# Two layers of graph attention on one core: layer 0's transposed operands kept in SBUF instead of going through DRAM

## The chip, the core and the metric

The kernel runs on one core of one Trainium2 chip. The metric is device time in microseconds (us) of one launch; less is better. A time is the median of several launches.

## The reference

There are 8 graphs of 2048 nodes with 128 features (`x`, f32) and an int32 adjacency matrix per graph. Its entries are 0 or 1, with ones on the diagonal. Layer 0, per graph:

```python
scores = leaky_relu(einsum('bnd,bmd->bnm', x * a_0, x), 0.2)
alpha  = softmax(where(adj == 1, scores, -9e15), axis=-1)   # kinds 2..4 do not occur with these inputs
x1     = layernorm(x + einsum('bnm,bmd->bnd', alpha, x))
```

Layer 1 is masked four-head attention on `x1`, with graph 0's mask for all graphs, then a residual and a layernorm:

```python
mask = where(adj[0] == 0, -1e9, 0);  q, k, v = split(x1 @ w_in.T + b_in)      # 4 heads of 32
out  = layernorm(x1 + softmax(q @ k.T / sqrt(32) + mask) @ v @ w_out.T + b_out)
```

## The kernel before

Work goes in tiles of 128 rows: 16 per graph, 128 (`TILES`) per layer. `layer0_single` does layer 0, `layer1` does layer 1 afterwards; a general `layer0` in between is skipped with these inputs. Every engine has its own stream of instructions, written out by hand, ordered by semaphores. All DMAs are issued by SP, in the order written, each behind its waits.

**A step of layer 0** (tile i) on TensorE (`step`, line 557): `score(i + 2)` in two halves of 1024 columns, each 6 matmuls 128x512 (three products of f32r high and low parts: high·high, low·high, high·low); 16 transposes of the probabilities (`turn`, four groups), each group copied from PSUM by ScalarE (L621); `turn_x` (L475), one transpose of a later tile of x; `turn_x1` (L527), `project` (L534, L536) for tile i-1; `values` (L520), the product with x. VectorE does, in this order, `norm(i-1)` (L747 to L758), `masked_max(i+2)` (L721) around `finish_norm(i-1)` (L764) and `copy_x(i)` (L703), then `copy_x1t`, `negate`, `leak(i+2)` (L741), `v_bias(i-1)`, and in graph 0 `make_mask1(i+3)` (L710). ScalarE turns int32 `adj` into a bf16 additive mask (`make_mask`, L616), takes the exponentials (L628) and copies. GpSimd splits things into high and low parts.

**The way of x.** The transposed x and the a-scaled transposed x, each as two f32r parts, are four "parts" per tile. For a later tile (20 tiles ahead, `LEAD`) SP loads `x_in` (L317), TensorE turns it, VectorE copies it to `xf`, GpSimd makes the four parts in `prep` (`split`, L402 to L408), SP stores them in DRAM (`store_prep`, L230, 256 KB a tile). From there SP loads the scaled parts of one tile into `q` (`load_q`, L248, 128 KB, three tiles ahead) and, in the last eight steps of a graph, the unscaled parts of the next graph into `xt` (`load_xt`, L263, four of 512 KB). Another 64 KB per tile bring the residual rows (`x_res`, L313). The first 20 tiles are prepared at the start in five "lots" of four (`turn_lot`, `read_lot`, `cast_lot`, `lower_lot`, `split_lot`, `store_lot`).

**Layer 1's mask** is made in graph 0: VectorE reads the int32 `adj` tile again (`make_mask1`, L710) and SP stores the 512 KB (L276). There, the load of a new `adj` tile into one of two buffers waits for both readers:

```python
def load_adj(i, p):
    if not (static(i) and i < 2):
        sp.wait_ge(mask_done, i - 1)
    if static(i) and 2 <= i < NT + 2:
        sp.wait_ge(mask1_done, i - 1)      # L236
    sp.dma_start(adj[p][:], row(adj_tiles, i)).then_inc(adj_loaded[p], 16)
```

**Loops.** TensorE: per graph a hardware loop (`Fori`) over pairs of tiles and the last two tiles written out; graphs 1 to 6 in an outer `Fori` of three turns of two graphs, so that the outer body holds 8 written-out tiles. Layer 1's TensorE has the same form (L1897). VectorE's first 16 tiles are written out, the rest is one loop of two tiles; GpSimd and ScalarE loop over two tiles.

Of the kernel before, what the change touches and what calls it, by code (L numbers as in the profile page):

```python
# [23 lines left out]
F32 = mybir.dt.float32  # L24
# [8 lines left out]
P = 128  # L33
NT = N // P
# [9 lines left out]
MASKED1 = -1.0e9  # L44
BEYOND = 1.0e30
# [30 lines left out]
def constants(nc, hold, io):  # L76
# [32 lines left out]
def layer0_single(nc, io, dram, c):  # L109

    with ExitStack() as hold:
# [12 lines left out]
        PARTS = 4  # L124
        LOT = BLOCKS
        LOTS = NT // LOT + 1

        LEAD = LOTS * LOT
        HELD = LOT
# [9 lines left out]
        lot_f = [sb(f"lot_f{j}", [D, LOT * P]) for j in range(LOTS - 1)]  # L139
        lot_q = [sb(f"lot_q{j}", [D, 2, LOT * P], F32R) for j in range(LOTS)]  # L140
        lot_x = sb("lot_x", [D, 2, LOT * P], F32R)
# [12 lines left out]
        x_res = pair(sb, "x_res", [P, D])  # L154
# [19 lines left out]
        x_loaded, q_loaded = pair(sem, "x_loaded"), pair(sem, "q_loaded")  # L174
        adj_loaded, res_loaded = pair(sem, "adj_loaded"), pair(sem, "res_loaded")
        graph_loaded = pair(sem, "graph_loaded")
        lot_loaded = [sem(f"lot_loaded{j}") for j in range(LOTS)]
        lot_stored = [sem(f"lot_stored{j}") for j in range(LOTS)]
# [3 lines left out]
        prep_stored, tail_stored = pair(sem, "prep_stored"), pair(sem, "tail_stored")  # L182
# [15 lines left out]
        lot_banks = [blocks[:, 0:BANK], blocks[:, BANK:2 * BANK], misc[:], av[:], av[:]]  # L198
# [11 lines left out]
        def xt_part(j, lo, hi):  # L210

            if static(j):
                return dram["xt"][j // NT, :, lo:hi, j % NT * P:j % NT * P + P]
            return dram["xt"][bass.ds(j // NT, 1), :, lo:hi, bass.ds((j % NT) * P, P)].rearrange("a d k n -> (a d) k n")

        with nc.Block() as block:
            @block.sync
            def _(sp):
                spares = [sp.alloc_register(f"l0_spare{k}") for k in range(3)]

                def ahead(*values):

                    for spare, value in zip(spares, values):
                        if not static(value):
                            sp.reg_mov(spare, sp.to_reg(value))
                    return [value if static(value) else spare for spare, value in zip(spares, values)]

                def store_prep(j, p):
                    sp.wait_ge(prep_done, j + (1 - LEAD))
                    sp.dma_start(xt_part(j, 0, PARTS), prep[p][:].bitcast(F32)).then_inc(prep_stored[p], 16)  # L230
# [8 lines left out]
                def load_q(i, p, n):  # L239

                    stored, read = ahead((n - LEAD // 2) * 16, (i - 1) * 2)
                    if static(i) and i < LEAD:
                        sp.wait_ge(lot_stored[i // LOT], 32 if i // LOT == LOTS - 1 else 16)
                    else:
                        sp.wait_ge(prep_stored[p], stored)
                    if not (static(i) and i < HELD + 2):
                        sp.wait_ge(scored, read)
                    sp.dma_start(q[p][:].bitcast(F32), xt_part(i, 2, PARTS)).then_inc(q_loaded[p], 16)  # L248

                def load_xt(b, buf, quarter):  # L250

                    stored, free = ahead(b * (NT // 2 * 16) + ((quarter + 1) * BLOCKS - LEAD) // 2 * 16, (b - 1) * (NT * 2))
                    if static(b) and b == 1 and quarter == 0:
                        sp.wait_ge(lot_stored[LOTS - 1], 32)
                    else:
                        sp.wait_ge(prep_stored[0], stored)
                        sp.wait_ge(prep_stored[1], stored)
                    if not (static(b) and b == 1):
                        sp.wait_ge(scored, free)
                    cols = slice(quarter * BANK, (quarter + 1) * BANK)  # L260
                    src = dram["xt"][b, :, 0:2, cols] if static(b) else \
                        dram["xt"][bass.ds(b, 1), :, 0:2, cols].rearrange("a d k n -> (a d) k n")
                    sp.dma_start(xt[buf][:, :, cols].bitcast(F32), src).then_inc(graph_loaded[buf], 16)  # L263

                def load_xv(b, buf, quarter):

                    if not (static(b) and b == 1):
                        sp.wait_ge(av_done, (b - 1) * (NT * GROUPS))
# [24 lines left out]
                def store_lot(j):  # L293
                    sp.wait_ge(lot_cast, j + 1)
                    sp.wait_ge(lot_rest, j)
                    b, at = divmod(j * LOT * P, N)
                    sp.dma_start(dram["xt"][b, :, 2:PARTS, at:at + LOT * P], lot_q[j][:].bitcast(F32)).then_inc(
                        lot_stored[j], 16)
                    if j == NT // LOT:
                        sp.wait_ge(lot_lo, LOTS)  # L300
                        sp.dma_start(dram["xt"][b, :, 0:2, at:at + LOT * P], lot_x[:].bitcast(F32)).then_inc(lot_stored[j], 16)

                def step(b, g, p):
# [5 lines left out]
                    if at is None or HELD - 1 <= at < TILES - 3:  # L309
                        load_q(i + 3, 1 - p, b * (NT // 2) + (g + 2 + p))  # L310
                    if at is None or at >= 2:
                        sp.wait_ge(y_done, i - 1)
                    sp.dma_start(x_res[p][:], row(x_tiles, i)).then_inc(res_loaded[p], 16)  # L313

                    if at is None or at >= 2:
                        sp.wait_ge(x_turned, i - 1)
                    sp.dma_start(x_in[p][:], row(x_tiles, (i + LEAD) % TILES)).then_inc(x_loaded[p], 16)  # L317
                    if at == 0:
                        store_mask1(1)
                        load_adj(3, 1)  # L320
                        store_mask1(2)
                    if at is None or at < TILES - 4:
                        load_adj(i + 4, p)
                    if at is not None and at + 2 < LOTS:
                        store_lot(at + 2)
                    if at != 0:
                        store_prep(i + (LEAD - 1), 1 - p)
                    if at is not None and 1 <= at < NT - 2:
                        store_mask1(at + 2)

                def graph(b, buf, last=False):

                    step(b, 0, 0)
                    step(b, 0, 1)

                    late = NT // 2 - 4
                    if static(b) and b == 0:
                        for g in range(1, late):
                            for p in range(2):
                                step(b, g, p)  # L340
                    else:
                        with sp.Fori(1, late) as g:
                            for p in range(2):
                                step(b, g, p)
                    for g in range(late, NT // 2):
                        for p in range(2):
                            step(b, g, p)
                            quarter = (g - late) * 2 + p - 1
                            if 0 <= quarter < GROUPS and not last:
                                load_xt(b + 1, 1 - buf, quarter)  # L350
# [3 lines left out]
                for j in range(NT // LOT):  # L354
# [21 lines left out]
                for p in range(2):  # L376
                    sp.wait_ge(tail_stored[p], TILES // 2 * TAIL_STORES * 16)
                    sp.wait_ge(x_loaded[p], TILES // 2 * 16)
                    sp.wait_ge(prep_stored[p], (TILES // 2 - p) * 16)
# [3 lines left out]
            def _(pool):  # L383
# [9 lines left out]
                def split(j, p):  # L393

                    copied, stored, before = ahead(j + 1, (j - p) * 8, j)
                    pool.wait_ge(c["made"], 2)
                    pool.wait_ge(x_copied, copied)
                    if not (static(j) and j < 2):
                        pool.wait_ge(prep_stored[p], stored)
                    if not (static(j) and j == 0):  # L400
# [3 lines left out]
                    pool.wait_ge(prep_f_done, j + 1)  # L404
# [1744 lines left out]
```

## Time and profile before

| | |
|---|---|
| median of 3 runs | 3259.98 us (3258.3 to 3264.72) |
| the profiled execution | 3261.83 us, of which the span from first to last instruction is 3260.0 us |
| layer 0 in that span | from 0 to 1207 us; layer 1 from 1223 us on |
| TensorE busy | 3163.2 us, 97% of the span |
| VectorE, ScalarE, GpSimd busy | 2706.7, 2709.1 and 671.1 us |
| DMA moved | 447.14 MB |

PE is TensorE's matmuls, PEld its weight loads, DVE VectorE, ACT ScalarE, POOL GpSimd, SPq the DMA issues of SP. The slices of the page are 81.5 us each; a digit is a busy share in tenths. PEclk 1.00 is 2.4 GHz. A number in brackets behind an instruction is the idle time of its engine before it, with what ended it. "x8" means that eight equal instructions were merged into the row. L numbers are lines of the kernel.

### The profile page before, as it was taken

To read this page: it belongs to the slowest core of one execution; us is meant where nothing else is said; L and a number is where in the kernel's file an instruction comes from. 1 tells how busy PE (TensorE), PEld (TensorE's weight loads), DVE (VectorE), ACT (ScalarE), POOL (GpSimd) and SP (SyncE) were. 2 spreads that over 40 slices of the span, in tenths; PEclk is the share of its full clock that TensorE was granted. 3 is DMA by queue.
4 is the path that set the end of the run, shared out by engine and by line. 5 is a ranking of instruction groups with operands and counts; after the bars stand their busy time and mean duration, and the time that the engine had idled before them with its cause. 6 is when DMAs were issued, how large, how long until landed. Compare 5 with 4: busy or idle time off the path is not lost.

```text
span 3260.0 us, 110725 instructions
## 1 busy us (share of the span) xinstructions
PE 3163.2 (97%) x35734; PEld 2803.3 (86%) x35734; DVE 2706.7 (83%) x6167; ACT 2709.1 (83%) x3857; POOL 671.1 (21%) x1551
## 2 busy tenths in 40 slices
PE   7999999999999978999999999999999999999999
PEld 6899999999999967888888888888888888888888
DVE  6877777777777747888888888888888888888888
ACT  5677777777777748999999998999998999999998
POOL 3544444444444430000000000000000000000000
PEclk8999999999999989999999999999999999999999
DMA  7989888888888744232232232132132132132211
GB/s 243 306 250 272 234 265 249 263 260 247 266 239 273 235 131 96 68 85 67 63 82 69 62 88 68 53 92 67 57 96 65 55 92 67 53 85 73 62 53 38
DMA packets 505297, 447.14 MB, mean 137 GB/s; under 512 B 52784, under 2 KB 461872, under 8 KB 488752
## 3 DMA queue, kind: packets, MB, share of 16 engines
q1 hardware_dynamic: 505136, 445.20, 46.7%
q8 instruction: 76, 1.25, 0.2%
q14 instruction: 85, 0.70, 0.1%
HBM read 325.19 MB, written 119.80 MB: 137 GB/s over the span
## 4 chain that ended last, share of the span: by engine, by line
PE 52%; issue 6%; DVE 3%; ACT 1%; SPq 1%; DVEq 0%; ACTq 0%; DMA 0%; POOLq 0%; POOL 0%
PE l_ring_ L1822 25%; PE l_scores_ L1801 13%; PE l_av_ L1839 11%; DVE l_t_ L1980 2%; PE l_ring_ L1853 2%; ACT l_pt_ L1930 1%; ACT l_t_ L1925 0%; DVE l_neg_max_ L1986 0%; SPq L1681 0%; PE l_ring_ L1847 0%; SPq L1674 0%; DVE l_normed_ L2035 0%; DVE l_part_max_ L1980 0%; ACTq L1929 0%; SPq L1701 0%
## 5 line engine op out<-in xcount | busy, mean ns | idle before, releaser
L1980 DVE CUSTOM_DVE_ANT_0 l_t_<-l_scores_,l_mask_ 128x1024 f32<-128x1024 f32 x1024 | 1226.0, 1221 | 123.6 <-PE l_scores_ L1801 36.2
L1822 PE MATMUL l_ring_<-c_ident,l_t_ 128*128 128x128 f32 x8192 | 1103.5, 275 | 8.1 <-issue 6.5
L1822 PEld LDWEIGHTS l_ring_<-c_ident,l_t_ 128*128 128x128 f32 x8192 | 949.9, 141 | 182.3 <-issue 35.5
L1925 ACT ACTIVATE l_t_<-l_t_,l_neg_max_ 128x2048 f32<-128x2048 f32 x512 | 1026.8, 2006 | 65.4 <-DVE l_neg_max_ L1986 57.0
L1930 ACT ACTIVATE l_pt_<-l_ring_ 128x512 f32<-128x512 f32 x1536 | 828.7, 592 | 135.8 <-PE l_ring_ L1822 128.1
L1801 PE MATMUL l_scores_<-l_keys_,l_q_ 96*128 96x512 f32 x2048 | 731.5, 439 | 23.4 <-DMA l_keys_<-kept_stacks 20.1
L520 PE MATMUL l_av_<-l_xv_,l_pt_ 128*128 128x128 f32 x4096 | 522.1, 276 | 0.0
L1839 PE MATMUL l_av_<-l_pt_,l_v_ 128*32 128x128 f32 x16384 | 500.2, 274 | 0.2 <-ACT l_pt_ L1930 0.2
L520 PEld LDWEIGHTS l_av_<-l_xv_,l_pt_ 128*128 128x128 f32 x4096 | 490.0, 193 | 0.1
L1839 PEld LDWEIGHTS l_av_<-l_pt_,l_v_ 128*32 128x32 f32 x16384 | 431.8, 110 | 58.8 <-issue 58.8
L621 ACT ACTIVATE l_pt_<-l_blocks_ 128x512 f32<-128x512 f32 x512 | 291.9, 596 | 189.4 <-PE l_blocks_ L508 189.4
L721 DVE CUSTOM_DVE_ANT_0 l_u_<-l_scores_,l_mask_ 128x1024 f32<-128x1024 f32 x256 | 313.5, 1225 | 123.0 <-PE l_scores_ L494 121.1
L1991 DVE COPY l_pt_<-l_ring_ 128x512 f32<-128x512 f32 x512 | 353.4, 690 | 74.5 <-PE l_ring_ L1822 58.6
L494 PE MATMUL l_scores_<-l_xt_,l_q_ 128*128 128x512 f32 x1488 | 406.6, 408 | 0.0
L1801 PEld LDWEIGHTS l_scores_<-l_keys_,l_q_ 96*128 96x128 f32 x2048 | 311.0, 192 | 31.3 <-issue 22.1
L1774 POOL TENSOR_TENSOR l_res_<-l_x_,c_b_out 128x128 f32<-128x128 f32 x128 | 58.3, 455 | 1273.4 <-DVE l_z_ L2017 1233.7
L741 DVE SCALAR_TENSOR_TENSOR l_t_<-l_u_ 128x2048 f32<-128x2048 f32 x128 | 294.8, 2303 | 23.8 <-PE l_blocks_ L508 10.9
L494 PEld LDWEIGHTS l_scores_<-l_xt_,l_q_ 128*128 128x128 f32 x1488 | 262.1, 189 | 43.9
L508 PE MATMUL l_blocks_<-c_ident,l_t_ 128*128 128x128 f32 x2048 | 288.7, 274 | 11.5 <-ACT l_pt_ L621 11.2
L508 PEld LDWEIGHTS l_blocks_<-c_ident,l_t_ 128*128 128x128 f32 x2048 | 245.4, 142 | 45.9 <-ACT l_pt_ L621 12.4
L616 ACT ACTIVATE l_mask_<-l_adj_,c_masked 128x2048 bf16<-128x2048 int32 x128 | 256.1, 2001 | 11.8 <-DMA l_adj_<-adj 11.8
L628 ACT ACTIVATE l_t_<-l_t_,l_neg_max_ 128x2048 f32<-128x2048 f32 x128 | 256.9, 2007 | 0.5 <-DVE l_t_ L741 0.5
(91 smaller groups left out, 2241.1 us busy)
## 6 DMA issues: line engine op xcount, KB each, us to landing
l_adj_<-adj SPq DMA_DIRECT2D x128, 1024.0 KB, 6.0
l_mask_<-kept_mask SPq DMA_DIRECT2D x128, 512.0 KB, 3.3
kept_stacks<-l_qk_ SPq DMA_DIRECT2D x384, 128.0 KB, 3.6
kept_xt<-l_prep_ SPq DMA_DIRECT2D x127, 256.0 KB, 6.1
l_q_<-kept_stacks SPq DMA_DIRECT2D x1536, 16.0 KB, 1.7
l_keys_<-kept_stacks SPq DMA_DIRECT2D x96, 256.0 KB, 4.3
kept_x1v<-l_x1v_ SPq DMA_DIRECT2D x128, 128.0 KB, 4.0
l_q_<-kept_xt SPq DMA_DIRECT2D x124, 128.0 KB, 2.3
```

The lines of the kernel that those rows point to most:

```text
L494: last = nc.tensor.matmul(scores[:, at:at + BANK], lot_q[0][:, q_part, i * P:(i + 1) * P] if held else q[p][:, q_part, :], xt[buf][:, x_pa ...
L508: last = nc.tensor.transpose(blocks[:, (g % 2) * BANK + k * P:(g % 2) * BANK + (k + 1) * P], t[p][:, m * P:(m + 1) * P], c["ident"][:])
L520: last = nc.tensor.matmul(av[:, 0:D], pt[:, m, :], xv[buf][:, m, :], start=(m == 0), stop=(m == NT - 1))
L721: nc.vector.tensor_tensor_reduce(out=u[:, cols], in0=scores[:, cols], in1=mask[p][:, cols], scale=1.0, scalar=-3.0e38, op0=ALU.add, op1=AL ...
L741: nc.vector.scalar_tensor_tensor(out=t[p][:], in0=u[:], scalar=LEAKY, in1=u[:], op0=ALU.mult, op1=ALU.max).then_inc(leaky_done, 1)
L1801: last = nc.tensor.matmul(scores[:, at:at + BANK], q[:, h, :], keys[buf][:, h, at:at + BANK], start=True, stop=True)
L1822: last = nc.tensor.transpose(bank(slot(h, g))[:, k * P:(k + 1) * P], t[:, h, m * P:(m + 1) * P], c["ident"][:])
L1839: last = nc.tensor.matmul(av[lanes, 0:P], v[:, m, lanes], pt[p][:, h, m, :], start=(m == 0), stop=(m == NT - 1))
L1925: nc.scalar.activation(t[:, h, :], t[:, h, :], ACT.Exp, bias=neg_max[:, h:h + 1], accum_out=row_sum[p][:, h:h + 1]).then_inc(prob_done, 1)
L1930: nc.scalar.activation(pt[p][:, h, g * BLOCKS:(g + 1) * BLOCKS, :].rearrange("p m n -> p (m n)"), bank(slot(h, g)), ACT.Copy).then_inc(pt_ ...
L1980: nc.vector.tensor_tensor_reduce(out=t[:, h, cols], in0=scores[:, cols], in1=mask[p][:, cols], scale=1.0, scalar=-3.0e38, op0=ALU.add, op1 ...
L1991: nc.vector.tensor_copy(pt[p][:, h, g * BLOCKS:(g + 1) * BLOCKS, :].rearrange("p m n -> p (m n)"), bank(slot(h, g))).then_inc(pt_dve, 1)
```

## The change

Four parts of a whole graph now stay in SBUF, in two buffers `xq` (current and next graph). GpSimd writes a tile's parts straight to their columns of the next graph's buffer, 18 tiles ahead; `score` reads both operands there. `store_prep`, `load_q`, `load_xt`, `x_res`, the fifth lot and `store_lot` are gone; the residual comes from `xv`. In the last graph there is no `x_in`, `turn_x`, `copy_x` and `split`. Layer 1's mask is made from the bf16 layer-0 mask, for which the masking constant is changed to one that bf16 holds exactly, so `load_adj` no longer waits for it (ScalarE's `make_mask` does, in graph 0). `make_mask1` now comes right behind `norm`. ScalarE's mask for tile 3 comes after the copies of step 0 instead of before. On TensorE, VectorE and GpSimd the 16 tiles of a graph are written out, with buffers and columns as constants; their outer `Fori` of three turns has a body of 32 tiles. Layer 1 is not changed.

```diff
+UNLINKED = -1.25 * 2.0 ** 55
...
-            pool.memset(c["masked0"][:], MASKED0)
+            pool.memset(c["masked0"][:], UNLINKED)
...
-        LOTS = NT // LOT + 1
-        LEAD = LOTS * LOT
+        LOTS = NT // LOT
+        LEAD = NT + 2
-        prep = pair(sb, "prep", [D, PARTS, P], F32R)
-        q = pair(sb, "q", [D, 2, P], F32R)
-        xt = pair(sb, "xt", [D, 2, N], F32R)
+        xq = pair(sb, "xq", [D, 4, N], F32R)
...
 SP: load_adj
-                    if static(i) and 2 <= i < NT + 2:
-                        sp.wait_ge(mask1_done, i - 1)
 SP: step
                         store_tail(i - LAG, (p - LAG) % 2)
-                        load_q(i + 3, 1 - p, b * (NT // 2) + (g + 2 + p))
-                    sp.dma_start(x_res[p][:], row(x_tiles, i)).then_inc(res_loaded[p], 16)
-                    sp.dma_start(x_in[p][:], row(x_tiles, (i + LEAD) % TILES)).then_inc(x_loaded[p], 16)
+                    if not last:
+                        load_x(i, p)
                         load_adj(i + 4, p)
-                        store_prep(i + (LEAD - 1), 1 - p)
-                    if at is not None and 1 <= at < NT - 2:
-                        store_mask1(at + 2)
+                    if at is not None and at + 1 < NT:
+                        store_mask1(at + 1)
 SP: before the first step
                 load_adj(0, 0)
-                sp.dma_start(t[1][:, 0:LOT * P].rearrange("p (t d) -> p t d", d=D),
-                             x_tiles[NT:NT + LOT].rearrange("t p d -> p t d")).then_inc(lot_loaded[-1], 16)
+                for p in range(2):
+                    load_x(p - 2, p)
+                load_adj(1, 1)
                 for name in ("w_qkv", "b_qk", "b_v", "w_out", "b_out"):
                     sp.dma_start(c[name][:], io[name]).then_inc(c["loaded"], 16)
-                load_adj(1, 1)
-                store_lot(1)
+                load_adj(2, 0)
+                load_adj(3, 1)
                 store_mask1(0)
-                load_adj(2, 0)
-                load_q(HELD, 0, 1)
-                load_q(HELD + 1, 1, 1)
 POOL: split
-                    pool.wait_ge(prep_stored[p], stored)
+                    if nt == 0 and not (static(b) and b == 1):
+                        pool.wait_ge(scored, read)
-                    nc.gpsimd.tensor_copy(prep[p][:, 0, :], xf[p][:])
+                    nc.gpsimd.tensor_copy(xq[buf][:, 0, cols], xf[p][:])
...
 PE: score
-                        pe.wait_ge(q_loaded[p], 16 * (n - HELD // 2))
-                        pe.wait_ge(graph_loaded[buf], (b + buf) * (2 * GROUPS * 8))
+                    elif nt == 0:
+                        pe.wait_ge(prep_done, (b - 1) * NT + (half + 1) * (NT // 2))
 PE: values
+                        if nt == 0 and not (static(b) and b == 0):
+                            pe.wait_ge(graph_loaded[buf], (b + buf) * (GROUPS * 8))
 PE: step
-                    turn_x(p, n)
+                    if not last:
+                        turn_x(i, p)
 PE, DVE, POOL: graph
-                    with pe.Fori(begin, NT // 2 - 1) as g:
-                        for p in range(2):
-                            step(b, buf, g, p, (b, buf))
-                    for p in range(2):
-                        step(b, buf, NT // 2 - 1, p, (b + 1, 1 - buf), end=last)
+                    for nt in range(NT):
+                        step(b, buf, nt, start=(static(b) and b == 0 and nt == 0), last=last)
 ACT: make_mask
+                    if static(i) and 2 <= i < NT + 2:
+                        act.wait_ge(mask1_done, i - 1)
 ACT: step
-                    if not (static(i) and i >= TILES - 3):
+                    if ahead and not start:
                         make_mask(i + 3, 1 - p, g + 2 + p)
...
+                    if ahead and start:
+                        make_mask(i + 3, 1 - p, g + 2 + p)
 DVE: make_mask1
-                    dve.wait_ge(adj_loaded[p], 16 * n)
+                    dve.wait_ge(mask_done, i + 1)
-                    nc.vector.tensor_scalar(mask1[p][:], adj[p][:], 0.0, MASKED1, ALU.is_equal,
+                    nc.vector.tensor_scalar(mask1[p][:], mask[p][:], UNLINKED, MASKED1, ALU.is_equal,
                                             ALU.mult).then_inc(mask1_done, 1)
 DVE: norm
-                    nc.vector.scalar_tensor_tensor(out=y[:], in0=av[:, 0:D], scalar=inv_sum[:], in1=x_res[p][:],
+                    nc.vector.scalar_tensor_tensor(out=y[:], in0=av[:, 0:D], scalar=inv_sum[:], in1=xv[buf][:, nt, :],
 DVE: step
...
+                    if static(b) and b == 0 and nt + 2 < NT:
+                        make_mask1(nt + 2, p)
                         masked_max(i + 2, p, 0)
```

## Rows read from the trace of the kernel before

**Rows 1.** The page's slices: PE busy and DMA engines busy, tenths, 40 slices.
```profile
PE   7999999999999978999999999999999999999999
DMA  7989888888888744232232232132132132132211
```
**Rows 2.** Windows: stretch, its length, busy us and instructions per engine, PEclk, DMA share, GB/s.
```profile
0.00:45.00 45.00, 25.05 (x109) 20.42 (x110) 25.85 (x33) 25.64 (x30) 11.77 (x23) 0.85 0.66 225
45.00:184.00 139.00, 129.47 (x947) 118.78 (x946) 113.36 (x238) 92.33 (x126) 67.64 (x139) 0.98 0.94 294
184.00:1183.00 999.00, 998.29 (x7551) 929.41 (x7550) 774.67 (x1776) 737.66 (x998) 452.95 (x1112) 1.00 0.83 250
...
1482.00:1989.00 507.00, 498.25 (x6765) 429.64 (x6763) 449.72 (x1034) 462.71 (x676) 32.63 (x65) 1.00 0.26 71
```
**Rows 3.** Timeline of 0 to 60 us: start, duration, engine, line, operation.
```profile
16.42 2.00 ACT L616 ACTIVATE l_mask_<-l_adj_,c_masked 128x2048 bf16<-128x2048 int32 x1 [1.88 <-DMA l_adj_<-adj]
...
17.07 2.29 DVE L741 SCALAR_TENSOR_TENSOR l_t_<-l_u_ 128x2048 f32<-128x2048 f32 x1
...
28.84 0.38 SPq L237 DMA_DIRECT2D l_adj_<-adj  x1
...
35.33 2.00 ACT L616 ACTIVATE l_mask_<-l_adj_,c_masked 128x2048 bf16<-128x2048 int32 x1 [9.61 <-DMA l_adj_<-adj]
...
37.86 1.12 PE L508 MATMUL l_blocks_<-c_ident,l_t_ 128*128 128x128 f32 x4 [11.25 <-ACT l_pt_ L621]
```
**Rows 4.** Waits of SP's DMA queue, 0 to 200 us: total, times, longest.
```profile
SPq L236 <- DVE l_mask_ L710: 36.4, 9, 12.3
```
**Rows 5.** Waits of PE, 0 to 200 us.
```profile
PE l_misc_ L475 <- DMA l_x_in_<-x: 9.4, 6, 3.2
```
**Rows 6.** Timeline of DVE: the `norm` product of tiles 0, 14 and 125.
```profile
45.12 0.35 DVE L751 SCALAR_TENSOR_TENSOR l_y_<-l_av_,l_inv_sum_,l_x_res_ 128x128 f32<-128x128 f32 x1
...
184.73 0.35 DVE L751 SCALAR_TENSOR_TENSOR l_y_<-l_av_,l_inv_sum_,l_x_res_ 128x128 f32<-128x128 f32 x1 [0.73 <-PE l_av_ L520]
...
1183.64 0.35 DVE L751 SCALAR_TENSOR_TENSOR l_y_<-l_av_,l_inv_sum_,l_x_res_ 128x128 f32<-128x128 f32 x1 [0.74 <-PE l_av_ L520]
```
**Rows 7.** Critical chain, its longest pieces: the two waits for nothing in layer 1.
```profile
1986.42 3.39 issue
...
2493.67 3.08 issue
```
**Rows 8.** Timeline of DVE, 95 to 114 us: making layer 1's mask.
```profile
103.16 1.22 DVE L710 TENSOR_SCALAR l_mask_<-l_adj_ 128x2048 bf16<-128x2048 int32 x1
```
**Rows 9.** Timelines of DVE and PE, 310 to 329 us: one step in steady state.
```profile
310.54 0.35 DVE L751 SCALAR_TENSOR_TENSOR l_y_<-l_av_,l_inv_sum_,l_x_res_ 128x128 f32<-128x128 f32 x1 [0.70 <-PE l_av_ L520]
...
311.54 0.15 DVE L758 TENSOR_SCALAR l_var_eps_<-l_mean_var_ 128x1 f32<-128x1 f32 x1
311.98 1.23 DVE L721 CUSTOM_DVE_ANT_0 l_u_<-l_scores_,l_mask_ 128x1024 f32<-128x1024 f32 x1 [0.29 <-PE l_scores_ L494]
...
313.13 0.34 DVE L764 TENSOR_SCALAR l_x1v_<-l_y_,l_mean_var_,l_rstd_ 128x128 f32<-128x128 f32 x1
313.39 0.28 DVE L703 COPY l_xf_<-l_misc_ 128x128 f32<-128x128 f32 x1
...
319.45 0.35 DVE L751 SCALAR_TENSOR_TENSOR l_y_<-l_av_,l_inv_sum_,l_x_res_ 128x128 f32<-128x128 f32 x1 [0.58 <-PE l_av_ L520]
...
311.65 1.04 PE L508 MATMUL l_blocks_<-c_ident,l_t_ 128*128 128x128 f32 x8
...
312.55 1.64 PE L494 MATMUL l_scores_<-l_xt_,l_q_ 128*128 128x512 f32 x6
...
314.46 0.27 PE L527 MATMUL l_misc_<-c_ident,l_x1v_ 128*128 128x128 f32 x1
```
**Rows 10.** DMA issues, 0 to 200 us: times, KB each, median us to landing.
```profile
kept_mask<-l_mask_ SPq DMA_DIRECT2D x16, 512.0 KB, 7.2
```
**Rows 11.** Timeline of PE, 1120 to 1260 us: the last step but one of layer 0.
```profile
1186.17 0.30 PE L527 MATMUL l_misc_<-c_ident,l_x1v_ 128*128 128x128 f32 x1 [0.90 <-DVE l_xf_ L703]
```

More of the change, by code:

```diff
@@ L218, in _, with load_x @@
             def _(sp):
[L219 to L230, printed above, removed]
+                def load_x(i, p):
+                    if not (static(i) and i < 0):
+                        sp.wait_ge(x_turned, i + 1)
+                    sp.dma_start(x_in[p][:], row(x_tiles, (i + LEAD) % TILES)).then_inc(x_loaded[p], 16)
                 def load_adj(i, p):
@@ L234, in load_adj @@
                         sp.wait_ge(mask_done, i - 1)
-                    if static(i) and 2 <= i < NT + 2:
-                        sp.wait_ge(mask1_done, i - 1)
                     sp.dma_start(adj[p][:], row(adj_tiles, i)).then_inc(adj_loaded[p], 16)
[L239 to L263, printed above, removed]
                 def load_xv(b, buf, quarter):
                     if not (static(b) and b == 1):
-                        sp.wait_ge(av_done, (b - 1) * (NT * GROUPS))
+                        sp.wait_ge(y_done, (b - 1) * NT)
                     begin = b * NT + quarter * BLOCKS
@@ L339, in graph @@
                             for p in range(2):
-                                step(b, g, p)
+                                step(b, g, p, last)
                     else:
@@ L547, in turn_lot @@
                     last.then_inc(lot_turned, 1)
-                for j in range(LOTS - 1):
+                for j in range(LOTS):
                     turn_lot(j)
                 for half in range(2):
-                    score(0, 0, 0, 0, 1, half)
-                turn_lot(LOTS - 1)
+                    score(0, 0, 0, 0, half)
+                pe.wait_ge(lot_lo, LOTS - 1)
+                turn_x(-2, 0)
                 for half in range(2):
-                    score(1, 1, 0, 0, 1, half)
-                def step(b, buf, g, p, following, start=False, end=False):
-                    i = b * NT + g * 2 + p
-                    n = b * (NT // 2) + g + 1
+                    score(1, 0, 0, 1, half)
@@ L562, in step @@
+                pe.wait_ge(x_copied, 1)
+                turn_x(-1, 1)
+                def step(b, buf, nt, start=False, last=False):
+                    i, p = b * NT + nt, nt % 2
+                    ahead = (b, buf, nt + 2) if nt + 2 < NT else (b + 1, 1 - buf, nt + 2 - NT)
+                    end = last and nt + 2 >= NT
                     if not end:
-                        score(i + 2, p, *following, n + 1, 0)
+                        score(i + 2, *ahead, 0)
                     turn(i, p, 0, start)
@@ L565, in step @@
                     turn(i, p, 1, start)
-                    if start:
-                        pe.wait_ge(lot_lo, LOTS)
-                    elif static(i) and i == 1:
-                        pe.wait_ge(x_copied, 1)
-                    else:
+                    if static(i) and i < 2:
+                        pe.wait_ge(x_copied, i + 2)
+                    elif not last:
                         pe.wait_ge(qk_f_done, 2 * (i - 1))
                         pe.wait_ge(v_done, i - 1)
-                    turn_x(p, n)
+                    if not last:
+                        turn_x(i, p)
@@ L582, in step @@
                     if not start:
                         project(i - 1)
-                    values(i, 2, buf, start)
-                    values(i, 3, buf, start)
-                def graph(b, buf, begin=0, last=False):
-                    with pe.Fori(begin, NT // 2 - 1) as g:
-                        for p in range(2):
-                            step(b, buf, g, p, (b, buf))
-                    for p in range(2):
-                        step(b, buf, NT // 2 - 1, p, (b + 1, 1 - buf), end=last)
@@ L595, in _, with graph @@
-                step(0, 0, 0, 0, (0, 0), start=True)
-                step(0, 0, 0, 1, (0, 0))
-                graph(0, 0, begin=1)
+                    values(i, 2, b, buf, nt)
+                    values(i, 3, b, buf, nt)
+                def graph(b, buf, last=False):
+                    for nt in range(NT):
+                        step(b, buf, nt, start=(static(b) and b == 0 and nt == 0), last=last)
+                graph(0, 0)
                 with pe.Fori(0, B // 2 - 1) as two:
@@ L601, in _ @@
                 graph(B - 1, 1, last=True)
-                pe.wait_ge(qk_f_done, 2 * (TILES - 1))
-                pe.wait_ge(v_done, TILES - 1)
-                turn_x1(TILES - 1, 1)
+                turn_x1(TILES - 1, 1, last=True)
                 project(TILES - 1)
@@ L675, in step @@
                 def step(i, p, g, start, end=False):
-                    if not (static(i) and i >= TILES - 3):
+                    ahead = not (static(i) and i >= TILES - 3)
+                    if ahead and not start:
                         make_mask(i + 3, 1 - p, g + 2 + p)
@@ L794, in _, with step @@
                     negate(i, i)
-                    if i == 1:
-                        lower_lot(LOTS - 1)
-                        dve.wait_ge(lot_turned, LOTS)
                     leak(i, i)
-                make_mask1(1, 1, 1)
-                make_mask1(2, 0, 2)
-                def step(i, p, g, start, end=False, make1=False):
+                    copy_x(i - 2, i)
+                    make_mask1(i, i)
+                def step(b, buf, nt, start=False, last=False):
+                    i, p = b * NT + nt, nt % 2
+                    end = last and nt + 2 >= NT
                     if not start:
-                        norm(i - 1, 1 - p, g + p)
+                        norm(i - 1, 1 - p, *((buf, nt - 1) if nt else (1 - buf, NT - 1)))
+                    if static(b) and b == 0 and nt + 2 < NT:
+                        make_mask1(nt + 2, p)
                     if not end:
@@ L809, in step @@
                         finish_norm(i - 1, 1 - p, static(i) and i < 3)
-                    copy_x(i, p)
+                    if not last:
+                        copy_x(i, p)
                     if not end:
@@ L819, in step, with graph @@
                         v_bias(i - 1, 1 - p)
-                    if make1:
-                        make_mask1(i + 3, 1 - p, g + 2 + p)
-                for i in range(NT):
-                    step(i, i % 2, i // 2, i == 0, make1=(i + 3 < NT))
-                with dve.Fori(NT // 2, TILES // 2 - 1) as g:
-                    for p in range(2):
-                        step(g * 2 + p, p, g, False)
-                for i in (TILES - 2, TILES - 1):
-                    step(i, i % 2, i // 2, False, end=True)
-                norm(TILES - 1, 1, TILES // 2)
+                def graph(b, buf, last=False):
+                    for nt in range(NT):
+                        step(b, buf, nt, start=(static(b) and b == 0 and nt == 0), last=last)
+                graph(0, 0)
+                with dve.Fori(0, B // 2 - 1) as two:
+                    graph(two * 2 + 1, 1)
+                    graph(two * 2 + 2, 0)
+                graph(B - 1, 1, last=True)
+                norm(TILES - 1, 1, 1, NT - 1)
                 finish_norm(TILES - 1, 1, False)
```

217 lines of the change are left out of this document (90 added, 127 removed).

## The prediction

> **What bounds the kernel now.** I read the page's slices first: DMA is at 80 to 90% in the first fourteen slices and at 20 to 30% afterwards, while PE is at 90% or more nearly everywhere [rows 1]. So layer 0 moves much, and it is not yet clear that this costs anything. The windows say where it does. From 184 to 1183 us PE is busy for 998.29 of 999 us at a granted clock of 1.00, at a DMA share of 0.83 [rows 2]: there TensorE is the bound, and a transfer that goes away is worth nothing. Between the `norm` products of tiles 14 and 125 lie 111 steps and 998.91 us [rows 6], 9.00 us a step. Before that it is different. In the first 45 us PE works 25 us, at a mean clock of 0.85, and from 45 to 184 us it loses 9.5 us at a DMA share of 0.94 [rows 2]. What the change can win lies in these 184 us, and a little at the end.
>
> The timeline shows the loss at the start. PE stands for 11.25 us until 37.86 us, waiting for a PSUM copy of ScalarE [rows 3]. ScalarE is not slow: its stream has the mask of tile 3 ahead of that copy, and that mask waits 9.61 us for its `adj` tile, whose load SP issues only at 28.84 us [rows 3]. SP was waiting for `make_mask1`, as it did for 36.4 us in the first 200 us [rows 4]. Whatever SP has queued behind this waits too: `x_in` arrives late, and TensorE loses 9.4 us at `turn_x` [rows 5]. So one in-order queue, held by a VectorE instruction, is behind both losses, together with a full DMA.
>
> **The change, part by part.**
>
> *The start.* Tile 0's `leak` ends at 19.36 us [rows 3], and I leave that as it is, since the first `adj` tile and the lots come as before. The second `adj` load moves ahead of five weights but behind 128 KB of `x_in`; ScalarE took its mask at 16.42 us [rows 3] and will about then. ScalarE then has: exponentials of tile 0 to 21.5, a cast of a lot (0.6), the mask of tile 2 (2.0), a cast (0.6), and the first two copies of step 0 by about 26. The load of `adj` for tile 2 is now issued when mask 0 is done, near 14 us, and for tile 3 near 18.4 instead of 28.84, and mask 3 stands behind the copies: the 9.61 us wait has no one left behind it. VectorE, which now is last, has from 19.36: two small copies (0.6), `masked_max` of tile 1 (2.5), `negate` (0.4), `leak` (2.3), three `make_mask1` (under 1.22 each [rows 8], taken as 0.9), `masked_max` of tile 2 (2.5), a copy (0.3), `negate` and `leak` (2.7): that is 14.0, so `norm` of tile 0 at about 33.5 us instead of 45.12 [rows 6], **-11.6 us**. The best that TensorE's own work allows is some 32.5. New waits here: `make_mask1` of tile 2 waits until the first mask store has landed, 7.2 us in this crowded stretch [rows 10] after its issue near 20.5, so to 27.7 where I have VectorE there at 26.8; behind it stand `masked_max`, `leak` and TensorE's next step. Bounds: -5 (such a wait for each of two stores) to -12.6.
>
> *The first graph.* From tile 0 to tile 14 the old kernel takes 139.61 us [rows 6]; 14 steps of 9.00 are 126.0. The difference is **-13.6 us** if nothing else holds TensorE. DMA: per tile 1024 KB `adj`, 512 KB mask, 64 KB `x_in`, 512 KB results and 64 KB as `xv`'s share, which are 2176 KB or 2.23 MB per 9.00 us, 248 GB/s. In steady state the old kernel moves 250 GB/s at a share of 0.83 and PE waits 0.7 us in 999 [rows 2], so this rate is carried. SP's order: `load_adj` waits for ScalarE's mask alone, and `load_x` comes behind `store_tail` as before, one step ahead of its `turn_x`. VectorE: `make_mask1` now stands between `norm` and `masked_max`, ahead of `finish_norm` and `copy_x`, for which `turn_x1` waits. That ring is 1.15 us (`norm` to its end), the mask, 1.15 (`masked_max`), 0.26 and 0.28 to the end of `copy_x`, and 4.99 from `turn_x1` to the next `norm` [rows 9]: 7.83 us plus the mask. The trace has no bf16 source; with an int32 source the mask takes 1.22 us [rows 8], which makes 9.05, or 0.05 too much, 0.7 us over 14 steps. Half the source bytes might be as little as half of it, 0.61, and anything below 1.17 costs nothing. I take 0.9, hence 0. The Trainium skill (VectorE: DVE Perf Modes, "The perf-mode tier table") gives 693 ns for 2048 bf16 columns; by it the term is 0 as well, by the row +0.7. Bounds of this part: -5 (half the stalls stay) to -13.6.
>
> *Graphs 1 to 6.* `store_prep`, `load_q`, `load_xt` and `x_res` are 576 KB of some 2.25 MB per step; they are hidden under TensorE, so they give only the 0.7 us that PE still waited [rows 2], for `x_in`: **-0.7**. GpSimd's `split` writes elsewhere, at the same size. The new waits are met early: the last tile of a graph is split in step 13, and its columns are wanted 2.5 us into step 14; GpSimd is busy for 453 of 999 us [rows 2]. `xv` lands half a graph ahead.
>
> *The jump back.* The new outer loops jump back twice over 32 tiles. Layer 1 has the same construction, and there TensorE waits 3.39 us at 1986.42 and 3.08 us at 2493.67 for nothing the profile shows, 507 us apart, which is two graphs, and only where its outer loop jumps [rows 7]. In layer 1 two graphs are 6765 matmuls [rows 2], so its body of 8 written tiles has 1691. Layer 0's old body has 8 x 68 = 544 (7551 in 111 tiles [rows 2]) and jumped back without a loss in that stretch. The new one has 32 x 68 = 2177, above the one that stalls. So I charge 3.39 + 3.08, **+6.5 us**, on the bounding engine. VectorE and GpSimd jump at about the same moment and I take their refetch as lying beside TensorE's. Bounds: 0 to +13.
>
> *The last graph and the end.* `turn_x` is gone from 14 saturated steps: nine transposes take 0.90 us, from 311.65 to 312.55 [rows 9], so 0.10 each, **-1.4**. In the last two steps `turn_x1` waits 0.90 us for `copy_x` [rows 11]; with it gone it waits for `finish_norm`, 0.26 earlier [rows 9]: **-0.5**. The waits dropped at SP's end were long met. Layer 1 is as it was.
>
> **Sum:** -11.6 - 13.6 - 0.7 + 6.5 - 1.9 = -21.3 us. Against the profiled execution's 3261.83 us that is 3240.5. That execution lies 1.85 us above the median, so against the median I forecast **3238.7 us**.
>
> **The rivals.**
>
> *The jump costs nothing* (fetched in time, or less than in layer 1, since a tile here has fewer instructions): -27.8, 3232 us. Against it: both jumps of layer 1 paid [rows 7]. Chance 0.13.
>
> *The engines pay in series.* The Trainium skill (Runtime: NRT & Kernel Launch, "Instruction fetch mechanics") says that a taken branch whose target is not among the few pages held must fetch before it goes on. The trace agrees for TensorE [rows 7]; no run here shows it for VectorE or GpSimd, which have only short loops so far. As a mechanism here: if `norm` comes late by its own refetch, and `turn_x1` with it, each jump costs one more 3.2 us: +6.5, 3245 us. Chance 0.12.
>
> *The wait moves.* `make_mask1` ahead of `masked_max` makes VectorE the bound in graph 0, or the mask stores hold it: -5 at the start and -5 to -9 in the first graph, so 3250 us. For it: 512 KB stores that take 7.2 us [rows 10]. Chance 0.16.
>
> *The change does nothing that lasts* (full DMA stays the limit of the first graph): within 0.2%. Chance 0.06.
>
> *Written-out code starves TensorE.* All 128 tiles are now straight code instead of a loop over two. If fetching it cost PE above 27.8 / 126 = 0.22 us a tile, the gain would be gone; at 0.3 us the result is 3270 us. Against it: layer 1's written tiles show no such gap and the two jumps are its only ones [rows 7]. Chance 0.05.
>
> **How the numbers follow.** The forecast has the remaining 0.48. A measurement of this kernel can tell about 0.2% (6.5 us) from no change. The rivals except the last two lie below 3253, with part of the third near it: faster 0.87, same 0.08, slower 0.05. The range of 3230 to 3251 takes in the first three rivals, and the bounds of the start and of the jump singly.
>
> **What would show it.** Right: ScalarE's mask 3 no longer ends PE's wait near 38 us, and `norm` of tile 0 lies near 33.5; SP's wait at `load_adj` for `make_mask1` is gone; tiles 0 to 14 take about 126 us; steps stay at 9.00 us in graphs 1 to 6 and at 8.9 in the last; DMA share near 0.65 from 200 us on; two idle times of PE of about 3 us, some 288 us apart, ended by "issue". Wrong: a wait of PE for VectorE in the first graph, `make_mask1` at 1.22 us or more, idle time ended by "issue" elsewhere, or a step above 9.00 in steady state.

## The result, and the profile after

The changed kernel takes 3239.89 us (median of 4 runs, 3237.93 to 3241.4) against 3262.35 us of the kernel before in the same comparison (4 runs): ratio 0.993, 95% interval 0.9913 to 0.9947. That is 22.5 us less, and 1.2 us from the predicted 3238.7. The profiled execution took 3241.4 us at a span of 3239.6.

The page's slices answer to [rows 1]: DMA mostly at 50 to 60% in layer 0 instead of 80 to 90%, PE as full as before.

```profile
PE   8999999999999969999999999999999999999999
DMA  7856656565656541222222232132132132132111
```

The windows answer to [rows 2] (the same columns). From 45 to 160 us PE loses nothing any more. In the long stretch it is idle for 3.8 of 1000 us, although the DMA share fell from 0.83 to 0.59.

```profile
0.00:45.00 45.00, 34.15 (x187) 28.35 (x188) 31.75 (x56) 31.27 (x38) 22.43 (x44) 0.96 0.75 258
45.00:160.00 115.00, 115.00 (x872) 107.17 (x872) 96.24 (x217) 85.89 (x117) 57.60 (x129) 1.00 0.84 247
160.00:1160.00 1000.00, 996.22 (x7520) 927.42 (x7519) 770.16 (x1759) 736.19 (x997) 425.43 (x1038) 1.00 0.59 186
```

The timeline of VectorE has the `norm` products of tiles 0, 14, 125 and 127 (L676 is L751 of before), which answer to [rows 6]:

```profile
33.78 0.35 DVE L676 SCALAR_TENSOR_TENSOR l_y_<-l_av_,l_inv_sum_,l_xv_ 128x128 f32<-128x128 f32 x1
...
159.59 0.35 DVE L676 SCALAR_TENSOR_TENSOR l_y_<-l_av_,l_inv_sum_,l_xv_ 128x128 f32<-128x128 f32 x1 [0.71 <-PE l_av_ L450]
...
1161.64 0.35 DVE L676 SCALAR_TENSOR_TENSOR l_y_<-l_av_,l_inv_sum_,l_xv_ 128x128 f32<-128x128 f32 x1 [0.71 <-PE l_av_ L450]
...
1176.33 0.35 DVE L676 SCALAR_TENSOR_TENSOR l_y_<-l_av_,l_inv_sum_,l_xv_ 128x128 f32<-128x128 f32 x1 [0.77 <-PE l_av_ L450]
```

Tile 0 comes 11.3 us earlier, and tiles 0 to 14 take 125.8 instead of 139.6 us. From there to tile 125 the new kernel takes 1002.05 us, 3.1 more than before. The timeline shows why: PE and DVE (L423 is `score`, L673 the start of `norm`) wait for nothing the profile shows, once after tile 47 and once after tile 79, where the outer loop jumps back.

```profile
458.03 2.15 PE L423 MATMUL l_scores_<-l_xq_ 128*128 128x512 f32 x6 [1.93 <-issue]
...
458.36 0.17 DVE L673 RECIPROCAL l_inv_sum_<-l_row_sum_ 128x1 f32<-128x1 f32 x1 [2.92 <-issue]
...
749.36 1.65 PE L423 MATMUL l_scores_<-l_xq_ 128*128 128x512 f32 x6 [1.86 <-issue]
...
749.81 0.16 DVE L673 RECIPROCAL l_inv_sum_<-l_row_sum_ 128x1 f32<-128x1 f32 x1 [2.97 <-issue]
```

The steps around the two jumps are 3.8 and 2.1 us longer than 8.99 us each. The first costs more than its wait, for the clock falls after it; the windows show a mean PEclk (third from the right) of 0.90 and 0.76, between the levels of 1.2 and 2.4 GHz, before it is back at 1.00:

```profile
455.00:460.00 5.00, 3.07 (x17) 2.36 (x17) 1.59 (x7) 1.87 (x1) 1.24 (x3) 0.90 0.60 155
460.00:465.00 5.00, 5.00 (x30) 4.63 (x29) 2.95 (x7) 3.66 (x5) 2.83 (x8) 0.76 0.57 203
465.00:470.00 5.00, 5.00 (x42) 4.79 (x40) 3.93 (x11) 3.11 (x4) 1.14 (x2) 1.00 0.09 28
```

The SP queue's waits in 0 to 200 us, which answer to [rows 4], no longer have `load_adj` behind `make_mask1`: it waits for ScalarE's mask alone, 15.5 us in all (L212). SP now waits mostly for finished tiles (L230, `store_tail`), which costs PE nothing from 45 to 160 us.

```profile
SPq L230 <- DVE l_x1v_ L699: 84.4, 18, 6.1
SPq L212 <- ACT l_mask_ L544: 15.5, 5, 4.8
```

### The profile page after: what moved, and what is told of

It reads as the page before. It is cut to its first block, busy times and chain, and to the rows that moved or that the text cites. A ratio compares the mean times of both kernels' runs of the same rounds, so it can differ in the third digit from the quotient of the medians.

```text
span 3239.6 us, 107612 instructions
## 1 busy us (share of the span) xinstructions
PE 3160.5 (98%) x35716; PEld 2801.3 (86%) x35716; DVE 2691.0 (83%) x6152; ACT 2707.1 (84%) x3854; POOL 640.6 (20%) x1480
## 4 chain that ended last, share of the span: by engine, by line
PE 51%; issue 6%; DVE 3%; ACT 1%; SPq 1%; DVEq 0%; ACTq 0%; DMA 0%; POOLq 0%; POOL 0%
PE l_ring_ L1748 25%; PE l_scores_ L1727 13%; PE l_av_ L1765 11%; DVE l_t_ L1906 3%; PE l_ring_ L1779 2%; ACT l_pt_ L1856 1%; ACT l_t_ L1851 0%; DVE l_neg_max_ L1912 0%; SPq L1607 0%; PE l_ring_ L1773 0%; SPq L1600 0%; DVE l_normed_ L1961 0%; DVE l_part_max_ L1906 0%; DVEq L57 0%; ACTq L1855 0%
## 5 line engine op out<-in xcount | busy, mean ns | idle before, releaser
L423 PE MATMUL l_scores_<-l_xq_ 128*128 128x512 f32 x1536 | 421.9, 410 | 5.2 <-issue 3.8
L423 PEld LDWEIGHTS l_scores_<-l_xq_ 128*128 128x128 f32 x1536 | 272.4, 191 | 52.1 <-issue 4.4
```

What stands on the lines that cost most here:

```text
L423: last = nc.tensor.matmul(scores[:, at:at + BANK], xq[buf][:, q_part, nt * P:(nt + 1) * P], xq[buf][:, x_part, at:at + BANK], start=(s == ...
```

## The experiments

All are timed in 3 rounds against the kernel before, which took 3259.8 to 3261.7 us beside them. "The changed kernel" is 3239.9 us, from its own comparison. The launches of one kernel lie 2 to 8 us apart, so a difference of 2 or 3 us between two medians shows nothing by itself; where a place in the kernel is named, it is read from the traces. The theory is that the gain is the in-order SP queue, freed from VectorE, and that the written-out loops take some of it back at their two jumps. The rivals are that the DMA volume made the gain, or that the jumps cost nothing of their own.

**Undoing the freed queue.** `sp_wait_back`:

```diff
 def load_adj(i, p):
                     if not (static(i) and i < 2):
                         sp.wait_ge(mask_done, i - 1)
+                    if static(i) and 2 <= i < NT + 2:
+                        sp.wait_ge(mask1_done, i - 1)
```

> The changed kernel, but load_adj waits for make_mask1 again in graph 0. Theory (an SP queue held by make_mask1 is a cause of the old losses): the adj tile of step 3 is issued near 26 us instead of 18, and steps 1 to 3 lose together 2 to 6 us, 3242 to 3246 us. Rival (a full DMA was the cause; with less traffic this wait hides): 3240.

Measured: 3256.79 us, ratio 0.999 (0.9981 to 1.0). 16.9 of the 22.5 us are gone, far more than I expected. `norm` of tile 0 is at 42.49 us, and tiles 0 to 14 take 134.1 us (the first two rows). The timeline shows what I had not counted: behind the two held `adj` loads (issued from 19.64 to 26.55) stand the first mask store and the `x_in` of step 0, so both land near 33.5 us, PE waits 9.36 us at `turn_x` and DVE 7.22 us at `make_mask1`.

```profile
42.49 0.35 DVE L678 SCALAR_TENSOR_TENSOR l_y_<-l_av_,l_inv_sum_,l_xv_ 128x128 f32<-128x128 f32 x1 [0.41 <-PE l_av_ L452]
...
176.62 0.35 DVE L678 SCALAR_TENSOR_TENSOR l_y_<-l_av_,l_inv_sum_,l_xv_ 128x128 f32<-128x128 f32 x1 [0.71 <-PE l_av_ L452]
```
```profile
19.64 6.91 SPq L214 DMA_DIRECT2D l_adj_<-adj  x2
...
26.60 0.42 SPq L227 DMA_DIRECT2D kept_mask<-l_mask_  x1
27.08 0.42 SPq L207 DMA_DIRECT2D l_x_in_<-x  x1
33.37 0.69 DVE L638 TENSOR_SCALAR l_mask_<-l_mask_ 128x2048 bf16<-128x2048 bf16 x1 [7.22 <-DMA kept_mask<-l_mask_]
33.57 0.44 PE L403 MATMUL l_misc_<-c_ident,l_x_in_ 128*128 128x128 f32 x1 [9.36 <-DMA l_x_in_<-x]
```

The waits of PE from 25 to 185 us name one cause, as in [rows 5], and the window shows that this is no full DMA: the share is 0.75.

```profile
PE l_misc_ L403 <- DMA l_x_in_<-x: 16.2, 8, 9.4
```
```profile
34.00:160.00 126.00, 120.40 (x882) 110.60 (x881) 99.04 (x222) 87.13 (x115) 56.83 (x128) 0.98 0.75 225
```

`sp_wait_start` has the same wait for tiles 2 and 3 alone:

```diff
+                    if static(i) and 2 <= i < 4:
+                        sp.wait_ge(mask1_done, i - 1)
```

> The changed kernel, where only the loads of adj tiles 2 and 3 wait for make_mask1 again. sp_wait_back lost 8.7 us to the norm of tile 0 and 8.3 us from there to tile 14. Theory (two separate losses of one wait: the first by the loads at the start, the second by the later ones): norm of tile 0 at 42 us, then 14 steps in 126 us, 3247 to 3250. Rival (the late start also causes the later stalls): 3256.

Measured: 3245.49 us (0.9956, 0.9939 to 0.9972), a little under the expected. `norm` of tile 0 is at 41.87 us and 14 steps take 125.8. So these are two losses, one by the loads at the start (8.1 us), one by the later ones, as the theory has it.

By these traces the held queue makes 8.7 of the 11.3 us won at tile 0 and 8.3 of the 13.8 us won from there to tile 14. The other 8.1 us no run separates. The kernel before held its queue at a DMA share of 0.94 [rows 2], this one at 0.75, and no run has the held queue and the extra traffic together.

**ScalarE's order.** `act_order_back` makes mask 3 ahead of the copies of step 0 again, `sp_act_back` does this and the SP wait together:

```diff
-                    if ahead and not start:
+                    if ahead:
                         make_mask(i + 3, 1 - p, g + 2 + p)
...
-                    if ahead and start:
-                        make_mask(i + 3, 1 - p, g + 2 + p)
```

> The changed kernel, but ScalarE makes the mask of tile 3 ahead of the copies of step 0 again. Theory (the old wait was for the late adj tile, which now lands in time): only the mask's own 2.0 us, norm of tile 0 at 34 to 36 us, 3240 to 3242. Rival (the order was the cause): norm of tile 0 near 43, 3249.

> Both of the above undone together. Theory (the late load and the order make the stall only together): the copies of step 0 wait for a mask whose adj tile is issued near 26 us and lands 6 us later, norm of tile 0 at 40 to 45 us, 3246 to 3252. Rival (the traffic removed is what matters): at most 3242.

Measured: 3243.27 us (0.9946, 0.9927 to 0.9965), `norm` of tile 0 at 34.87; and 3254.75 us (0.998, 0.9971 to 0.999), at 42.51. Both lie a little above what I expected. The order is worth 1.1 us at the start, and nothing where the load is late (42.51 against 42.49). My theory that the two make the stall together fell: the held queue alone makes one, through `x_in` and not through ScalarE as in [rows 3]. The other 2.3 us of the first median are within the spread of launches; in its profile the steps at the two jumps cost 12.3 us instead of 5.9, with the same TensorE code.

**The DMA volume.** `traffic_back` moves 576 KB more per step, as much as the change took away, for nothing:

```diff
+        extra = pair(sem, "extra")
...
+                    if not (static(i) and i < 2):
+                        sp.wait_ge(extra[p], (i - p) * 8)
+                    sp.dma_start(dram["xt"][B + p, :, 0:9, 0:P], x_tiles[0:9].rearrange("t p d -> p t d")).then_inc(extra[p], 16)
...
```

> The changed kernel, with an extra DMA of 576 KB per step of layer 0 (a copy of nine tiles of x to unused DRAM in pieces of 512 bytes), as much as the change took away. It adds nothing to the output. Theory (in steady state the traffic was hidden): steps stay at 8.99 us in graphs 1 to 6; in graph 0, where it makes the DMA nearly full again, 0 to 5 us, 3240 to 3245. Rival (the DMA volume was the limit of graph 0): tiles 0 to 14 take about 139 us again, 3253.

Measured: 3245.83 us (0.9956, 0.9942 to 0.997). That is just above the range of the theory. Graph 0 does not mind: 125.8 us for 14 steps, with a full DMA at 315 GB/s (the window of 34 to 160 us):

```profile
34.00:160.00 126.00, 126.00 (x956) 117.38 (x955) 106.28 (x239) 94.45 (x128) 63.40 (x140) 1.00 1.00 315
```

The loss is at the two jumps, in a place neither theory had named. PE waits there three times as long as in the changed kernel, and the clock falls to a mean of 0.51, nearly its lower level of 1.2 GHz (second fence, first jump); the steps around them cost 16.8 us instead of 5.9.

```profile
463.13 2.92 PE L428 MATMUL l_scores_<-l_xq_ 128*128 128x512 f32 x6 [5.98 <-issue]
...
759.03 1.21 PE L428 MATMUL l_scores_<-l_xq_ 128*128 128x512 f32 x2 [6.21 <-issue]
```
```profile
455.00:460.00 5.00, 2.15 (x20) 1.96 (x18) 1.49 (x2) 2.51 (x3) 1.12 (x2) 1.00 1.01 302
460.00:465.00 5.00, 1.87 (x5) 1.49 (x6) 1.15 (x5) 0.00 (x0) 0.92 (x3) 0.51 0.89 230
465.00:470.00 5.00, 5.00 (x30) 4.39 (x29) 2.68 (x5) 3.06 (x5) 1.76 (x5) 0.80 0.42 169
```

The packet records of the trace show the delay. TensorE's code comes in 16 KB packets of the queue `q8 instruction` (in `dve_pool_straight`, below, where TensorE still jumps and VectorE and GpSimd do not, it is the only instruction queue with a packet there). In the changed kernel such a packet starts 1.4 and 1.0 us after the branch of each jump, here 5.3 and 5.7 us after it, and in all four places PE's next matmul comes 2.6 to 2.8 us behind the start of the packet. The DMA rows of two stretches at the first jump here (packets, MB, share) show none of `q8` before 460.4 us and one after it:

```profile
q1 hardware_dynamic: 1031, 1.51, 94.9%
q14 instruction: 2, 0.02, 0.8%
...
q1 hardware_dynamic: 1311, 0.66, 83.2%
q8 instruction: 1, 0.02, 2.1%
```

The stretches are 455.2 to 460.4 and 460.4 to 463.2 us. `traffic_straight` is the test: the same traffic in `l0_straight` (below), which has no jump in layer 0.

> The extra 576 KB per step of traffic_back, in the kernel l0_straight whose layer 0 has no jump. traffic_back was 6 us slower than the changed kernel, though its graph 0 was not, and TensorE waited 6.0 and 6.2 us at the two jumps instead of 1.9. Theory (traffic only makes the fetch at a jump slower): as l0_straight, 3231 to 3233 us. Rival (the traffic costs by itself): 3236 to 3238.

Measured: 3229.14 us (0.9907, 0.989 to 0.9923), not above `l0_straight`. So the traffic costs time only through the jumps.

**The jumps.** `l0_straight` writes out all graphs on TensorE, VectorE and GpSimd; `pe_straight` does it on TensorE alone, `dve_pool_straight` on the other two. On each engine:

```diff
-                with pe.Fori(0, B // 2 - 1) as two:
-                    graph(two * 2 + 1, 1)
-                    graph(two * 2 + 2, 0)
+                for b in range(1, B - 1):
+                    graph(b, b % 2)
```

> Layer 0's outer loop is written out on TensorE, VectorE and GpSimd, so nothing jumps back over 32 tiles. In the changed kernel the steps around the two jumps took 3.8 and 2.1 us more than 9.0 each. Theory (the jump is a price of its own): no TensorE wait for 'issue' in layer 0, 6 us less, 3234 us against the changed kernel's 3239.9. Rival (straight code has to be fetched too, so the price spreads over the tiles): no change, 3240, with steps above 8.99 us.

> Only TensorE's outer loop of layer 0 is written out; VectorE and GpSimd still jump. Theory (TensorE's own fetch and the lower clock after it are the price, VectorE's 2.9 us lie beside it with about 1 us of slack): part of the price stays as a TensorE wait for VectorE of about 2 us per jump, 3235 to 3237. If TensorE's fetch alone counts: 3234. Rival (VectorE's late norm is what costs): 3240.

> Only VectorE's and GpSimd's outer loops of layer 0 are written out; TensorE still jumps. Theory (TensorE's own fetch is the price): 3239 to 3240, with two TensorE waits for 'issue' of 1.9 us. Rival (VectorE's late norm costs): 3234 to 3236.

Measured: 3231.09 us (0.9912, 0.9895 to 0.9929), 3232.52 us (0.9916, 0.9899 to 0.9933) and 3237.35 us (0.9935, 0.9918 to 0.9951). The first two lie below what I expected (3234, and 3235 to 3237), the third between its theory and its rival. In `l0_straight` every step from 0 to 111 is 8.97 to 9.00 us, so straight code costs nothing here, and PE has no idle time in the long stretch:

```profile
160.00:1156.00 996.00, 996.00 (x7534) 927.67 (x7534) 769.86 (x1762) 737.03 (x998) 425.78 (x1041) 1.00 0.59 186
```

With TensorE written out, VectorE's refetch still costs: PE waits for its `copy_x`, and two steps are 2.0 and 1.8 us long by it (first row: PE in `pe_straight`). With the others written out, TensorE's own fetch stays (second row: PE in `dve_pool_straight`), with 1.9 and 2.4 us.

```profile
462.14 0.30 PE L461 MATMUL l_misc_<-c_ident,l_x1v_ 128*128 128x128 f32 x1 [1.74 <-DVE l_xf_ L628]
```
```profile
457.33 1.66 PE L422 MATMUL l_scores_<-l_xq_ 128*128 128x512 f32 x6 [1.64 <-issue]
```

So in these profiles each of the two has a price near 2 us a jump, and together they cost 2 to 4 in the changed kernel's, and more in others: with the same TensorE code and traffic the two jumps cost 12.3 us in `act_order_back`, 9.4 in `sp_wait_back`, 6.7 in `sp_act_back` and 6.9 in `sp_wait_start`. The theory holds in that TensorE's jump has a price of its own, but not in its claim that VectorE's lies beside it for free. Which is dearer is not shown: by the medians TensorE's is (7.4 us gone against 2.5), but the launches of the two kernels overlap (3231.26 to 3236.86 and 3234.32 to 3239.83). GpSimd's jump was never written out alone.

**Layer 1.** `both_straight` is `l0_straight` with layer 1's TensorE written out by the same edit; `before_l1_straight` is the kernel before with that edit in layer 1 alone.

> Layer 0 as in l0_straight, and layer 1's outer loop on TensorE written out too. In the changed kernel the four tiles around layer 1's two jumps took 7.1 and 6.3 us more than others. Theory (a jump costs its wait and then a stretch at a lower clock): 6 us less in layer 0 and 13 in layer 1, 3220 to 3222 us. Rival (only the waits named 'issue' count, 3.1 and 3.3 us there): 3227 to 3228. Second rival (straight code pays elsewhere): 3234 or more.

> The kernel before the change, with layer 1's outer loop on TensorE written out and nothing else. The step around each of its two jumps was 5.0 and 5.8 us longer than the median step. Theory (a jump costs its wait and a stretch at a lower clock): 10 to 11 us less, 3249 to 3251. Rival (only the waits named 'issue', 3.4 and 3.1 us): 3253 to 3255.

Measured: 3216.56 us (0.987, 0.9853 to 0.9886; 3215.79 to 3218.04) and 3250.1 us (0.997, 0.996 to 0.998). The second is as expected, the first below its theory (3220 to 3222). It beats both kernels, by 23 us the changed one. The windows of the changed kernel at layer 1's first jump show where much of that lies: 3.1 us of waiting, then 10 us at a clock of 0.58.

```profile
1962.00:1966.00 4.00, 0.90 (x5) 0.74 (x5) 2.11 (x6) 0.40 (x1) 0.00 (x0) 0.78 0.16 43
1966.00:1976.00 10.00, 9.85 (x92) 7.92 (x91) 3.45 (x7) 6.63 (x9) 0.00 (x0) 0.58 0.03 8
1976.00:1986.00 10.00, 10.00 (x128) 8.96 (x127) 9.35 (x23) 8.59 (x13) 1.00 (x2) 1.00 0.54 161
```

Not all of it is the jumps. From `l0_straight` to `both_straight` layer 1 is 13.9 us shorter between its first and last residual sum (`l_z_`). Of this, 9.6 us lie in the steps around the two jumps and 4.3 in the other steps of the written-out graphs, 0.05 us in each. What shortens those was not tested.

## Why the prediction was right

Summed over the profiles, layer 0 to `norm` of tile 127 takes 22.9 us less (1199.2 to 1176.3), and the rest of the span 2.4 more. So the spans differ by 20.4 us where 21.3 were predicted; of the 22.5 us between the medians 2.4 come from the kernel before, which was slower in the comparison than in the time that I forecast from. That the forecast is met within 1.2 us is in part luck: layer 0 gave 1.6 us more than predicted, the rest lost 2.4 that I had not counted, and the price of the jumps could have come out several us higher. Step by step:

- *The start*, -11.6 predicted, -11.3 measured. VectorE's `leak` of tile 0 came 0.8 us later than before (17.85), the three `make_mask1` took 0.69 instead of the assumed 0.9, and the mask store I feared held no one. But the reason I gave is only half right: I put weight on ScalarE's order, and that is worth 1.1 us. The held SP queue makes 8.7 us, through the `x_in` and the mask store behind the `adj` loads (`sp_wait_back`); what the rest is stays open.
- *The first graph*, -13.6 predicted, -13.8 measured. "This rate is carried" was too cautious: even 315 GB/s is (`traffic_back`). That "a full DMA" was "behind both losses, together with" the queue is not borne out as it stands: a full DMA alone costs the first graph nothing, and the held queue alone, at a share of 0.75, makes 17.0 of the 25.1 us up to tile 14. Whether the full DMA made the held queue dearer in the kernel before is one candidate for the other 8.1.
- *`make_mask1`* took 694 ns from bf16, against 1.22 us from int32 [rows 8]; the ring of [rows 9] stays below a step, and steps are 8.99 us. The Trainium skill's figure (VectorE: DVE Perf Modes, "The perf-mode tier table"), 693 ns, agrees with this row of 45 to 160 us:

```profile
L636 DVE TENSOR_SCALAR l_mask_<-l_mask_ 128x2048 bf16<-128x2048 bf16 x11 | 7.6, 694 | 0.0
```

- *Graphs 1 to 6*, -0.7 predicted, -1.0 measured from tile 14 to tile 111 (872.96 to 877.79 us, less the 5.9 of the jumps), so the removed traffic gave next to nothing there, as forecast.
- *The jump back*, +6.5 predicted, +5.9 in this profile (3.8 and 2.1). The sum agrees, but by luck, for its working does not, and other kernels with the same jumps paid 6.7 to 12.3. I took layer 1's waits of 3.39 and 3.08 us as the price; here TensorE waits 1.9 us, and a lower clock and VectorE's own refetch make up the rest. `l0_straight` has a median 8.8 us lower (3239.89 - 3231.09), but of the 9.0 us between the two profiled spans 5.9 lie in graphs 1 to 6 and 3.7 behind layer 0, where the code is the same (-0.6 at the start). With more traffic the difference is 16.7 (3245.83 - 3229.14). "I take their refetch as lying beside TensorE's" failed: where VectorE and GpSimd alone jump, it costs 2.0 and 1.8 us. The Trainium skill's rule (Runtime: NRT & Kernel Launch, "Instruction fetch mechanics") that such a branch has to fetch first is now seen on VectorE too, with 2.92 and 2.97 us. The rival in which the engines pay in series is not borne out: the profile of the changed kernel has 5.9 us for both together, where `pe_straight` has 3.7 and `dve_pool_straight` 4.3, and its 3245 us lies above every launch of the changed kernel (3241.4 at most).
- *The rival "the wait moves"* takes only the larger of its two losses in the first graph: -5 at the start with -5 to -9 there gives 3254 to 3250, so with the smaller one it lies above the stated range. Its waits did not come.
- *The last graph*, -1.4 predicted, -1.7 measured (14 steps of 8.88 instead of 9.00); the last two steps, -0.5 predicted, -0.9 measured (7.35 each instead of 7.75 and 7.80).
- *"Layer 1 is as it was"* is true of its code, not of its time. By the steps between its output projections, the two jumps exceed the median step by 7.7 and 7.0 us in the changed kernel and by 5.0 and 5.8 before: +3.9 us, which I had not foreseen. It is not shown to come from the change: behind `norm` of tile 127 the changed kernel and the five with its TensorE code (those of the queue, of the order and `traffic_back`) take 2058.7 to 2063.4 us, and the kernel before, with 2060.8, lies among them.

## What to carry to other kernels

Look at what is queued behind a waiting DMA issue: here one wait of a load for a compute engine cost 17 of 3260 us. The traffic that gave the change its name was hidden: 576 KB more per step cost nothing where no engine jumped back over a long body. Such a jump made TensorE, and in layer 0 VectorE, wait for code, longer on TensorE in layer 0 with the extra traffic, and some of the waits were followed by a stretch at a lower clock. In this kernel the same body written out cost nothing. Take the price of such a stall from the steps around it, not from the idle time alone, and from several runs: the same two jumps cost 5.9 to 12.3 us.

## What the runs showed of the hardware beyond that

TensorE's waits at layer 0's jumps were 1.8 to 3.3 us in the changed kernel and the four with its TensorE code and traffic, beside a DMA share of 0.4 to 0.5 during the wait, and 6.0 and 6.2 us in `traffic_back`, beside 0.9 and 0.8. Traffic is not all that sets them: in layer 1 the waits were 2.9 to 3.6 us beside a share of 0.1 to 0.2, over a shorter body. Layer 1's jumps exceed a median step by 4.4 to 7.7 us over four kernels with the same code there (before, changed, `l0_straight`, `traffic_back`). What sets that spread stays open: in the traces, both the waits and the clock after them differ, also between kernels whose TensorE code is the same from end to end.
